# A ring of 23 experts' weights in place of 11, and expert buffers placed on the dispatch's row buffers

## The chip, the core and the metric

The kernel runs on one core of a Trainium2 chip. The time is device microseconds of one execution; before, the median of three runs is 2205.42 us (2204.11 to 2210.18).

## The reference

One decoder layer in float32 on 4 x 1024 tokens of width 256: a selective scan (state space) layer, cross attention to 64 keys, and a mixture of 64 experts, 8 of them chosen per token, with a shared expert beside them. The part that matters here:

```python
topk_idx, w = _route(xf, router_w, e_bias)          # 8 of 64 experts per token
order = jnp.argsort(topk_idx.reshape(-1), stable=True)
sorted_x = xf[order // K]                            # 32768 rows, sorted by expert
g = jax.lax.ragged_dot(sorted_x, gate_w, group_sizes)    # [256, 128] per expert
u = jax.lax.ragged_dot(sorted_x, up_w, group_sizes)
o = jax.lax.ragged_dot(silu(g) * u, down_w, group_sizes) # [128, 256] per expert
routed = zeros.at[order // K].add(o * w)
out = x + shared(xf) + routed
```

The experts draw different numbers of tokens (a bias is added to the scores), so that some own many tiles of 128 rows and some few.

## The kernel before

The stages follow one another: scan, cross attention with the routing and dispatch of rows woven in, routed experts, and a last gather that sums eight rows per token. The dispatch writes each token's normalised row eight times to `d_rows` in HBM, in pages of 128 slots that belong to one expert. The expert stage walks 320 slot tiles in a fixed unrolled order, expert by expert: ScalarE loads a tile of rows eight tiles ahead, TensorE transposes it, multiplies by gate and up, transposes the hidden rows and multiplies by down, and GpSimd scatters the result to `d_outs`. The weights of an expert (192 KB, in two halves) lie in a ring in SBUF. SyncE fills the ring's 11 places during the cross attention, and then loads expert e when the last tile of expert e - 11 is through (`e_dn_ok`); each half waits for the same half of the expert before. TensorE waits for the expert's halves in `e_gate_up`.

Of the kernel before, what the change touches and what calls it, by code (L numbers as in the profile page):

```python
# [24 lines left out]
BATCH, SEQ, D = 4, 1024, 256  # L25
TOKENS = BATCH * SEQ
TILES = TOKENS // P
CHUNK = 512
CHUNKS = TOKENS // CHUNK
PER_SEQ = SEQ // CHUNK  # L30
QT = CHUNK // P
KD = D // P
# [6 lines left out]
EXPERTS, TOPK, GROUPS, TOPG = 64, 8, 8, 4  # L39
EPG = EXPERTS // GROUPS  # L40
HID, SHARED = 128, 512
SG = SHARED // P
SLOT_TILES = TOKENS * TOPK // P + EXPERTS
SLOTS = SLOT_TILES * P
ROW = D + 8
RING = 11
EB = 8
ZEROS = EB
DROWS = 3
# [27 lines left out]
def wait_apart(engine, sem, value, met, count):  # L77


    if isinstance(value, int):  # L80
        wait_from_one(engine, sem, value)
    else:
        value = engine.to_reg(value)
        engine.wait_ge(met, count)
        engine.wait_ge(sem, value)


def wait_from_one(engine, sem, count):

    if not isinstance(count, int) or count > 0:  # L90
        engine.wait_ge(sem, count)
# [45 lines left out]
def decoder_layer(nc, x, w_in, w_xp, chan, w_out, ctx_t, attn_w, attn_b, bv_rows, bo_rows, router_w, e_bias,  # L137
                  sh_gu, sh_dn, experts, ident, before, ones, head_mask, sel_c, before_g, places, spare, tile_no, out):
    stack = ExitStack()
    with stack:  # L140
# [3 lines left out]
        def sem(name):  # L144
            return stack.enter_context(nc.semaphore(name))
# [38 lines left out]
        ar = Arena(arena_t, WORDS)  # L184
# [15 lines left out]
        ar = Arena(arena_t, WORDS)  # L200
# [21 lines left out]
        ar = Arena(arena_t, WORDS)  # L222
# [10 lines left out]
        ar.at = 0  # L233
        r_ring = ar.take(RING, 3 * D)
        ar.at = 0
# [13 lines left out]
        x_on = ar.take(HEADS, HD)  # L249
        x_oT = ar.take(KD, P)  # L250
        x_end = ar.at
        ar.at = RING * 3 * D
        d_xnT1 = ar.take(KD, CHUNK)
        assert ar.at <= x_end
        ar.at = x_end

        s_places = s_ct[:, :, :].rearrange("p j n -> p (j n)")
        r_slot = s_places[:, 0:TILES * TOPK].rearrange("p (j k) -> p j k", k=TOPK)
        r_sloti = s_places[:, TILES * TOPK:].rearrange("p (j k) -> p j k", k=TOPK).bitcast(I32)
        m_mark = ar.at  # L260
        r_xn = ar.take(TILES, D)
        e_end = ar.at
        r_w = ar.take(TILES, EXPERTS)
        r_val = ar.take(TILES, EXPERTS)
        at = ar.at
# [9 lines left out]
        assert ar.at <= s_words  # L275
        ar.at = x_late
        r_gu = ar.take(2, KD, SHARED)
        d_row = [ar.take(TOPK, ROW) for _ in range(DROWS)]
        x_zero = d_row[DROWS - 1]
        assert ZEROS == TOPK  # L280
        d_xnT = (ar.take(KD, CHUNK), d_xnT1)
# [39 lines left out]
        RING_PARTS = slice(0, 3 * D // 2), slice(3 * D // 2, 3 * D)  # L321
# [11 lines left out]
        GB = 4  # L333
        ar.at = s_words
        g_rows = [ar.take(TOPK, D) for _ in range(GB)]


        (ld_spare, ld_a, ld_s, ld_b, ld_r, ld_dn, zeroed, setup, ln_var, sqrt_done, shift_ok, v_step,
# [21 lines left out]
        ld_x = [sem(f"ld_x{i}") for i in range(CHUNKS // 2)]  # L360
        d_idx_ok = [sem(f"d_idx_ok{b}") for b in range(DROWS)]
        d_row_ok = [sem(f"d_row_ok{b}") for b in range(DROWS)]
        d_sent = [sem(f"d_sent{b}") for b in range(DROWS)]
        ld_ring = [sem(f"ld_ring{h}") for h in range(2)]
# [110 lines left out]
        def _(sp):  # L475
# [82 lines left out]
            sp.wait_ge(x_res_ok, TILES)  # L558
            for h, part in enumerate(RING_PARTS):
                sp.dma_start(r_ring[:, 0, part], experts[0][:, part]).then_inc(ld_ring[h], 16)  # L560
            with sp.Fori(1, RING) as e:
                for h, part in enumerate(RING_PARTS):
                    sp.wait_ge(ld_ring[h], e * 16)
                    sp.dma_start(r_ring[:, e, part], experts[e][:, part]).then_inc(ld_ring[h], 16)
# [4 lines left out]
            sp.wait_ge(r_eid_st, 2 * 16)  # L569
            for n, view in enumerate((r_eid, r_row)):  # L570
                sp.dma_start(view, d_eid[n:n + 1, :]).then_inc(r_eid_ld, 16)

            with sp.Fori(RING, EXPERTS) as e:
                done = sp.value_load(r_endi[0:1, bass.ds(e - RING, 1)], min_val=0, max_val=SLOT_TILES)
                for h, part in enumerate(RING_PARTS):
                    wait_apart(sp, ld_ring[h], e * 16, ld_x[0], 2 * 16)
                    if h == 0:
                        sp.wait_ge(e_dn_ok, done)
                    sp.dma_start(r_ring[:, e % RING, part], experts[e][:, part]).then_inc(ld_ring[h], 16)

# [78 lines left out]
        def _(act):  # L659
# [236 lines left out]
            def e_places(t):  # L896

                _, first = nc.values_load_multi_w_load_instructions(
                    r_row[0:1, t:t + 4], engines=(ACT_ENGINE,), min_val=0, max_val=SLOTS - P,
                    skip_runtime_bounds_check_because="r_tables keeps every entry between zero and SLOTS - P")  # L900
                return list(first)
# [1018 lines left out]
```

## Time and profile before

| | before |
|---|---|
| median of 3 runs | 2205.42 us |
| profiled execution | 2210.45 us, span 2208.6 us |
| TensorE busy over the span | 1861.9 us (84%) |
| first gate and up matmul of the expert stage, last one | 1530.4 us, 2075.4 us |
| TensorE busy in 1700 to 1800, 1800 to 1900, 1900 to 2000 us | 98.56, 89.13, 99.55 us |
| granted clock in 1820 to 1830, 1830 to 1840 us | 0.83, 0.66 |
| four half loads of weights in 1821 to 1832 us, issue to landing | 2.65, 2.42, 2.33, 2.53 us |
| SyncE at the ring's loads in 1200 to 2208 us, waiting for a place | 203.7 us in 13 waits |

Times are in microseconds of the profiled execution, counted from the start of its span. PE is TensorE, DVE VectorE, ACT ScalarE, POOL GpSimd; SPq is SyncE's own sequence of instructions, which issues DMAs. The clock is the share of full speed that was granted to TensorE. L1319 is the gate and up matmul, L578 SyncE's wait for a place of the ring, `in_experts` the experts' weights in HBM, and L1330 the down matmul, whose semaphore frees a place.

### The profile page before, as it was taken

The page shows a single profiled execution, that of the slowest core. Times are in us where ns is not written, and L with a number is a line of the kernel's source. Part 1 is how long each engine was busy: PE and PEld are TensorE (multiplying, and loading weights), DVE is VectorE, ACT ScalarE, POOL GpSimd, SP SyncE. Part 2 cuts the span into 40 slices and gives each one's busy share as a digit, 9 for nine tenths or more (in the row PEclk, how much of TensorE's full clock was granted, in tenths as well). Part 3 has the DMA queues.
Part 4 walks back from the last instruction along what each step waited for, and adds up shares of the span by engine and source line. Part 5 has one row for each costly group of instructions (what it writes and reads, how often), then busy time and mean ns, then how long its engine had stood idle before and what let it go on. Part 6 is the DMA issues. An engine that isn't in the chain of part 4 may idle for free.

```text
span 2208.6 us, 39211 instructions
## 1 busy us (share of the span) xinstructions
PE 1861.9 (84%) x9016; PEld 1276.2 (58%) x9016; DVE 1678.8 (76%) x3756; ACT 1189.9 (54%) x2140; POOL 1225.2 (55%) x905
## 2 busy tenths in 40 slices
PE   6994689898988999897998889898999998999600
PEld 2331445565555555565876765555888877888500
DVE  5887899998999999996679974454666665666588
ACT  3577587776777777773667763332333333333200
POOL 0000798787979788781106777764555554555400
PEclk9997799999999999998999989999999999999855
DMA  3335413222131313224992234223776777666487
GB/s 128 137 134 204 131 51 102 77 67 97 49 100 45 99 42 105 95 61 155 340 337 89 100 131 156 101 89 108 221 209 196 206 217 229 185 163 164 172 330 275
DMA packets 176861, 325.63 MB, mean 147 GB/s; under 512 B 22690, under 2 KB 130212, under 8 KB 165668
## 3 DMA queue, kind: packets, MB, share of 16 engines
q1 hardware_dynamic: 97476, 168.14, 23.8%
q10 hardware_dynamic: 51552, 78.65, 12.5%
q0 software_dynamic: 27648, 76.58, 9.3%
q8 instruction: 90, 1.47, 0.3%
q14 instruction: 95, 0.78, 0.1%
HBM read 173.61 MB, written 149.69 MB: 146 GB/s over the span
## 4 chain that ended last, share of the span: by engine, by line
PE 58%; DVE 19%; issue 9%; ACT 6%; DMA 5%; ACTq 1%; POOL 1%; DVEq 1%; POOLq 0%; SPq 0%
PE psum L1319 12%; DVE arena L1475 8%; PE psum L1330 6%; PE psum L1071 6%; PE psum L1038 5%; PE psum L1255 5%; PE psum L1310 3%; DMA arena<-d_outs 3%; PE psum L979 3%; PE psum L1268 3%; DVE arena L1492 2%; PE psum L982 2%; ACT arena L744 2%; PE psum L1087 2%; ACT psum L771 2%
## 5 line engine op out<-in xcount | busy, mean ns | idle before, releaser
L1475 DVE TENSOR_TENSOR_SCAN arena<-psum,arena 128x512 f32<-128x512 f32 x512 | 621.8, 1265 | 36.1 <-ACT psum L771 28.7
L616 POOL TENSOR_TENSOR arena<-arena 128x2048 f32<-128x2048 f32 x128 | 580.4, 4535 | 0.1
L654 POOL DMA_INDIRECT d_outs<-arena x320 | 307.6, 961 | 254.8 <-DVE arena L1817 145.1
L771 ACT ACTIVATE psum<-arena,a_neg 128x512 f32 (+1 forms) x512 | 350.4, 689 | 128.9 <-DVE arena L1475 125.3
L1038 PEld LDWEIGHTS psum<-s_ident,arena 128*128 128x128 f32 x2048 | 243.0, 145 | 301.5 <-ACT arena L744 115.2
L1071 PE MATMUL psum<-arena,s_ident 128*128 128x512 f32 x768 | 405.1, 610 | 0.0
L1038 PE MATMUL psum<-s_ident,arena 128*128 128x128 f32 x2048 | 313.2, 284 | 70.6 <-ACT arena L744 53.5
L1319 PE MATMUL psum<-arena 128*128 x1280 | 334.0, 384 | 12.5 <-issue 5.9
L647 POOL DMA_INDIRECT d_rows<-arena,s_ct x256 | 248.6, 971 | 91.3 <-issue 75.7
L744 ACT ACTIVATE arena<-psum,s_ct 128x512 f32<-128x512 f32 x384 | 259.0, 675 | 46.4 <-PE psum L1038 34.2
L1809 DVE TENSOR_TENSOR arena<-arena,psum 128x128 f32<-128x128 f32 x320 | 91.9, 287 | 198.3 <-ACT arena L915 198.3
L1319 PEld LDWEIGHTS psum<-arena 128*128 128x128 f32 x1280 | 220.8, 193 | 30.8 <-issue 13.8
L915 ACT ACTIVATE arena<-psum 128x128 f32<-128x128 f32 x320 | 88.7, 277 | 240.2 <-PE psum L1319 214.4
L1330 PE MATMUL psum<-arena 128*128 x640 | 194.7, 386 | 0.6
L908 ACT COPY arena<-psum 128x256 f32<-128x256 f32 x320 | 119.0, 372 | 114.8 <-PE psum L1310 105.8
L1817 DVE COPY arena<-psum 128x256 f32<-128x256 f32 x320 | 133.3, 416 | 0.7 <-PE psum L1330 0.7
L1310 PE MATMUL psum<-s_ident,arena 128*128 128x128 f32 x640 | 123.4, 275 | 4.8 <-DMA arena<-d_rows 4.8
L592 POOL MEMSET arena<- 128x128 f32 x1 | 0.2, 204 | 227.2 <-DMA d_delta<-arena 227.2
L1857 DVE SCALAR_TENSOR_TENSOR res<-arena,res 128x256 f32 x256 | 102.7, 478 | 24.5 <-DMA arena<-d_outs 24.5
L1071 PEld LDWEIGHTS psum<-arena,s_ident 128*128 128x128 f32 x768 | 120.0, 197 | 0.8 <-issue 0.5
L1255 PE MATMUL psum<-arena 128*128 128x512 f32 x256 | 116.7, 608 | 1.5 <-ACT arena L864 1.5
L1330 PEld LDWEIGHTS psum<-arena 128*128 128x128 f32 x640 | 97.0, 192 | 28.6 <-issue 5.7
(208 smaller groups left out, 2785.2 us busy)
## 6 DMA issues: line engine op xcount, KB each, us to landing
d_rows<-arena SPq DMA_DIRECT2D x40, 1056.0 KB, 12.3
arena<-d_rows ACTq DMA_DIRECT2D x320, 132.0 KB
arena<-d_bc SPq DMA_DIRECT2D x128, 256.0 KB, 3.3
arena<-d_outs ACTq DMA_DIRECT2D x32, 1024.0 KB, 7.1
arena<-in_experts SPq DMA_DIRECT2D x128, 192.0 KB
arena<-d_delta SPq DMA_DIRECT2D x9, 1024.0 KB, 4.9
arena<-d_xc SPq DMA_DIRECT2D x9, 1024.0 KB, 8.1
arena<-d_sz SPq DMA_DIRECT2D x9, 1024.0 KB, 6.9
```

What stands on the lines that cost most here:

```text
L616: nc.gpsimd.tensor_tensor(c_dbx[:, n % 2, :].rearrange("p (g t) -> p g t", g=DG), c_u[:, c % 2, :].rearrange("p (g t) -> p g t", g=DG), b, ...
L647: pool.indirect_dma_start(d_rows, bass.IndirectOffsetOnAxis(ap=r_sloti[:, j, k:k + 1], axis=0), d_row[b][:, k, :], None).then_inc(d_sent[b ...
L654: pool.indirect_dma_start(d_outs, bass.IndirectOffsetOnAxis(ap=e_idx[b], axis=0), e_o[b], None).then_inc(e_st[b], 16)
L744: nc.scalar.activation(c_hs[:, k % HSRING, :], psum[:, HT + turn_no(c, n, q) % 2, :], ACT.Identity, scale=s_ct[:, bass.ds(c * QT + q, 1), ...
L771: nc.scalar.activation(psum[:, DA + g % DA_BANKS, :], c_delta[:, c % 2, g * CHUNK:(g + 1) * CHUNK], ACT.Exp, scale=a_neg[:, g, n:n + 1]).t ...
L1038: ins = turn(psum[:, HT + turn_no(c, n, q) % 2, g * P:(g + 1) * P], c_h[:, n % HSLOTS, g, q * P:(q + 1) * P], s_ident[:, :])
L1071: mm(psum[:, YT + q, :], s_ident[:, :], c_hs[:, (n * BY_ACT + q) % HSRING, :], start=(n == 0), stop=(n == STATE - 1)).then_inc(c_sum_ok, 1)
L1255: ins = mm(psum[:, 2 + g % 2 * 2 + w, :], r_gu[:, w, kd, g * P:(g + 1) * P], d_xnT[s % 2][:, kd, :], start=(kd == 0), stop=(kd == KD - 1))
L1310: ins = turn(psum[:, t % 2, k * P:(k + 1) * P], e_xs[t % EB][:, k * P:(k + 1) * P], s_ident[:, :])
L1319: ins = mm(psum[:, 2 + t % 2, 0:2 * HID], e_xT[t % 2][:, k, :], r_ring[:, eid[t % 4] % RING, k * D:(k + 1) * D], start=(k == 0), stop=(k = ...
L1330: mm(psum[:, 6 + t % 2, 0:D], e_hT[t % 2], r_ring[:, eid[t % 4] % RING, 2 * D:3 * D], start=True, stop=True).then_inc(e_dn_ok, 1)
L1475: nc.vector.tensor_tensor_scan(c_h[:, n % HSLOTS, g, :], psum[:, DA + g % DA_BANKS, :], c_dbx[:, n % 2, g * CHUNK:(g + 1) * CHUNK], c_carr ...
```

## The change

The ring has 23 places. Places 0 to 10 are filled as before; places 11 to 22 cover SBUF that holds the cross attention's buffers, `d_xnT1` and the normalised rows `r_xn`, and are filled in a second loop, when the transposes and copies that read those have ended. From then on expert e takes the place of expert e - 23. The expert stage's own buffers (`e_xs`, `e_o` and so on) move from where `r_xn` lay to where the dispatch's row buffers `d_row` lie.

```diff
--- before.py
+++ after.py
@@ -43,7 +43,8 @@
 SLOT_TILES = TOKENS * TOPK // P + EXPERTS
 SLOTS = SLOT_TILES * P
 ROW = D + 8
-RING = 11
+RING = 23
+FIRST_RING = 11
 EB = 8
 ZEROS = EB
 DROWS = 3
@@ -249,17 +250,16 @@
         x_on = ar.take(HEADS, HD)
         x_oT = ar.take(KD, P)
         x_end = ar.at
-        ar.at = RING * 3 * D
+        ar.at = FIRST_RING * 3 * D
         d_xnT1 = ar.take(KD, CHUNK)
-        assert ar.at <= x_end
+        assert FIRST_RING * 3 * D <= ar.at <= x_end
         ar.at = x_end
 
         s_places = s_ct[:, :, :].rearrange("p j n -> p (j n)")
         r_slot = s_places[:, 0:TILES * TOPK].rearrange("p (j k) -> p j k", k=TOPK)
         r_sloti = s_places[:, TILES * TOPK:].rearrange("p (j k) -> p j k", k=TOPK).bitcast(I32)
-        m_mark = ar.at
         r_xn = ar.take(TILES, D)
-        e_end = ar.at
+        assert RING * 3 * D <= ar.at
         r_w = ar.take(TILES, EXPERTS)
         r_val = ar.take(TILES, EXPERTS)
         at = ar.at
@@ -275,7 +275,9 @@
         assert ar.at <= s_words
         ar.at = x_late
         r_gu = ar.take(2, KD, SHARED)
+        m_mark = ar.at
         d_row = [ar.take(TOPK, ROW) for _ in range(DROWS)]
+        e_end = ar.at
         x_zero = d_row[DROWS - 1]
         assert ZEROS == TOPK
         d_xnT = (ar.take(KD, CHUNK), d_xnT1)
@@ -333,6 +335,7 @@
         GB = 4
         ar.at = s_words
         g_rows = [ar.take(TOPK, D) for _ in range(GB)]
+        assert ar.at <= e_end - TILES * TOPK
 
 
         (ld_spare, ld_a, ld_s, ld_b, ld_r, ld_dn, zeroed, setup, ln_var, sqrt_done, shift_ok, v_step,
@@ -558,7 +561,7 @@
             sp.wait_ge(x_res_ok, TILES)
             for h, part in enumerate(RING_PARTS):
                 sp.dma_start(r_ring[:, 0, part], experts[0][:, part]).then_inc(ld_ring[h], 16)
-            with sp.Fori(1, RING) as e:
+            with sp.Fori(1, FIRST_RING) as e:
                 for h, part in enumerate(RING_PARTS):
                     sp.wait_ge(ld_ring[h], e * 16)
                     sp.dma_start(r_ring[:, e, part], experts[e][:, part]).then_inc(ld_ring[h], 16)
@@ -569,6 +572,16 @@
             sp.wait_ge(r_eid_st, 2 * 16)
             for n, view in enumerate((r_eid, r_row)):
                 sp.dma_start(view, d_eid[n:n + 1, :]).then_inc(r_eid_ld, 16)
+
+            sp.wait_ge(r_tp_ok, CHUNKS * KD)
+            sp.wait_ge(d_tp_ok, CHUNKS * KD)
+            sp.wait_ge(d_gu_ok, CHUNKS * SG)
+            for b in range(DROWS):
+                sp.wait_ge(d_row_ok[b], (TILES - b + DROWS - 1) // DROWS)
+            with sp.Fori(FIRST_RING, RING) as e:
+                for h, part in enumerate(RING_PARTS):
+                    wait_apart(sp, ld_ring[h], e * 16, ld_x[0], 2 * 16)
+                    sp.dma_start(r_ring[:, e, part], experts[e][:, part]).then_inc(ld_ring[h], 16)
 
             with sp.Fori(RING, EXPERTS) as e:
                 done = sp.value_load(r_endi[0:1, bass.ds(e - RING, 1)], min_val=0, max_val=SLOT_TILES)
```

## Rows read from the trace of the kernel before

**Rows 1.** Timeline of TensorE: start us, us, engine, line, operation, tiles, count [idle before <-releaser].

```profile
1815.20 1.03 PE L1319 MATMUL psum<-arena 128*128 x4
...
1824.85 1.81 PE L1319 MATMUL psum<-arena 128*128 x4 [5.00 <-DMA arena<-in_experts]
...
1833.14 2.07 PE L1319 MATMUL psum<-arena 128*128 x4 [4.99 <-issue]
...
1839.26 1.03 PE L1319 MATMUL psum<-arena 128*128 x4
```

**Rows 2.** SyncE's waits, 1760 to 1860 us: us in total, times, longest us.

```profile
SPq L578 <- PE psum L1330: 37.0, 5, 11.4
```

**Rows 3.** Table of windows: us, engines' busy time, clock, DMA share, GB/s.

```profile
1830.00:1840.00 10.00, 6.86 (x22) 5.43 (x23) 2.23 (x9) 1.30 (x4) 1.43 (x2) 0.66 0.65 183
...
1545.00:1560.00 15.00, 15.00 (x84) 12.68 (x83) 9.73 (x40) 6.20 (x19) 8.86 (x10) 1.00 0.75 234
```

## The prediction

> In the routed experts' stage TensorE sets the pace: one slot tile about every 1.63 us, with the 64 experts' weights streamed through the ring by SyncE. Only at one place does the stream fail. Between the first matmuls of the tile at 1815.20 and of the one at 1839.26, five tiles pass in 24.06 us; at 1.63 us each they should take 8.15. The two long gaps, 5.00 and 4.99 us, end at weight loads, and behind them the same four matmuls take 1.81 and 2.07 us where 1.03 is usual, as the granted clock had fallen to 0.66 [rows 1, 3]. So the starved ring costs about 15.9 us, all of it on the path to the end, since the scatter and the gather follow in order.
>
> The cause is a run of experts with few tiles: each needs two halves loaded one after the other at some 2.6 us, 5.2 us per expert, while one tile lasts 1.63 us. In the 100 us around it SyncE had first stood 37.0 us waiting for a ring place to come free [rows 2]. With 23 places it runs 12 experts further ahead, some 62 us of loading at that pace; that is more than the 10.9 us of gaps, so I expect the stall to vanish.
>
> What is added: 24 half loads in one burst at about 1514 us, lasting near 60 us, beside the first tile loads. The DMA queues were busy 0.75 of the time in 1545 to 1560 while PE never idled [rows 3], and tiles are loaded eight ahead, about 13 us, so this costs 0 to 3 us at the start of the stage. The new places of the expert buffers change no order of work. Sum: 2205.4 - 15.9 + 1 = 2190.5 us.
>
> The strongest way to the other side: the burst delays the first row loads and the scatters so that TensorE starves at the beginning of the stage by more than the 15.9 us, say 25 us, which would end at 2214 us. I predict 2190.5 us, range 2186 to 2202; faster by over 0.3% 0.86, within 0.3% 0.11, slower 0.03.

## The result, and the profile after

The change makes the kernel faster: 2194.28 us, median of 8 runs (2186.53 to 2201.79), against 2209.72 us for the kernel before in its runs taken together with the earlier ones (8 runs, 2204.11 to 2212.97). The ratio is 0.993, with a 95% interval of 0.9913 to 0.9946. The medians differ by 15.4 us, and the interval of the ratio stands for 12 to 19 us. The profiled execution of the changed kernel took 2195.67 us, with a span of 2193.8 us.

The lines of the changed kernel are 13 higher here: L1332 is the gate and up matmul (before L1319), L1338 the transposition of the hidden rows (L1325), L1343 the down matmul (L1330), L591 SyncE's wait for a place of the ring (L578). First, for each kernel, the row of all gate and up matmuls: their shortest, median and longest duration in ns, and when the first and the last one start. The kernel before:

```profile
L1319 PE MATMUL psum<-arena x1280: 379/379/791, 1530.4 to 2075.4; 128*128 x183
```

The changed kernel:

```profile
L1332 PE MATMUL psum<-arena x1280: 379/379/790, 1531.4 to 2060.7; 128*128 x183
```

From the first to the last the stage takes 2075.4 - 1530.4 = 545.0 us before and 2060.7 - 1531.4 = 529.3 us after, 15.7 us less. What follows it, to the end of the span, is 133.2 us before (2208.6 - 2075.4) and 133.1 us after (2193.8 - 2060.7); what precedes it is 1.0 us longer in the second trace. 15.7 + 0.1 - 1.0 = 14.8 us, the whole difference of the two spans.

Inside the stage the place is exact. Engine waits of TensorE from 1540 us to 2100 us in the kernel before (us in total, times, longest us):

```profile
PE psum L1319 <- issue: 5.9, 2, 5.0
PE psum L1319 <- DMA arena<-in_experts: 5.0, 1, 5.0
PE psum L1325 <- DVE arena L1809: 1.3, 1, 1.3
```

and the same view of the changed kernel, where that stretch has one line:

```profile
PE psum L1338 <- DVE arena L1822: 1.5, 1, 1.5
```

The two lines of the gate and up matmul, 10.9 us in three gaps of 0.88, 5.00 and 4.99 us, are gone; a short wait for VectorE that both kernels have stays. Two of the three gaps are put down to "issue", which means that the profile shows no releaser for them. SyncE's own issues tell what it was, since SyncE asks for an expert's second half as soon as that of the expert before has landed. In the kernel before, with the starts of TensorE's matmuls beside them:

```profile
1817.86 0.34 SPq L579 DMA_DIRECT2D arena<-in_experts  x1
1817.87 1.12 PE L1319 MATMUL psum<-arena 128*128 x4 [0.88 <-issue]
...
1824.84 0.34 SPq L579 DMA_DIRECT2D arena<-in_experts  x1
...
1833.13 0.34 SPq L579 DMA_DIRECT2D arena<-in_experts  x1
```

TensorE starts at 1817.87, 1824.85 and 1833.14 us, each time 0.01 us behind SyncE. Both were set going by the same landing, that of the second half of expert 43, 45 and 48: all three gaps are waits for weights.

The windows where the stall was (columns as in [rows 3]) now read, in the changed kernel:

```profile
1820.00:1830.00 10.00, 10.00 (x58) 8.44 (x57) 6.54 (x26) 4.09 (x13) 5.92 (x7) 1.00 0.84 255
1830.00:1840.00 10.00, 10.00 (x56) 8.20 (x55) 6.54 (x26) 3.86 (x13) 5.75 (x6) 1.00 0.87 258
```

TensorE is busy for all of both windows at a granted clock of 1.00 (2.4 GHz), where the second had 6.86 us and 0.66 before [rows 3]. That 0.66 is a mean: in the kernel before the clock was at half, 1.2 GHz, for all of the matmuls right behind the last gap.

```profile
1833.20:1835.00 1.80, 1.80 (x4) 1.34 (x5) 0.00 (x0) 0.00 (x0) 0.00 (x0) 0.50 0.76 196
```

The timeline of TensorE in the changed kernel, where [rows 1] had the gaps:

```profile
1815.72 1.03 PE L1332 MATMUL psum<-arena 128*128 x4
1817.35 1.03 PE L1332 MATMUL psum<-arena 128*128 x4
...
1825.49 1.03 PE L1332 MATMUL psum<-arena 128*128 x4
...
1833.63 1.03 PE L1332 MATMUL psum<-arena 128*128 x4
```

Eleven tiles pass in 17.91 us between the first and the last of these, 1.63 us each. The five tiles that took 24.06 us before start here at 1817.35 us (the 172nd tile of the stage and those behind it, in both kernels) and take 8.14 us: the stall alone was worth 15.9 us.

At the start of the stage, where the burst of 24 half loads runs, the timeline of TensorE in the changed kernel is:

```profile
1529.30 1.32 PE L1323 MATMUL psum<-s_ident,arena 128*128 128x128 f32 x4 [5.46 <-DMA arena<-d_rows]
1531.38 2.07 PE L1332 MATMUL psum<-arena 128*128 x4 [0.76 <-DMA arena<-in_experts]
...
1538.20 1.03 PE L1332 MATMUL psum<-arena 128*128 x4
...
1547.97 1.03 PE L1332 MATMUL psum<-arena 128*128 x4
...
1549.99 1.03 PE L1332 MATMUL psum<-arena 128*128 x4
...
1594.96 1.03 PE L1332 MATMUL psum<-arena 128*128 x4
```

and of the kernel before:

```profile
1519.67 3.19 PE L1268 MATMUL psum<-s_wout,s_win 128*128 128x256 f32 x14
...
1527.64 1.09 PE L1310 MATMUL psum<-s_ident,arena 128*128 128x128 f32 x4 [4.78 <-DMA arena<-d_rows]
...
1530.40 2.07 PE L1319 MATMUL psum<-arena 128*128 x4 [1.67 <-ACT arena L908]
...
1536.66 1.03 PE L1319 MATMUL psum<-arena 128*128 x4
...
1592.27 1.03 PE L1319 MATMUL psum<-arena 128*128 x4
```

The first wait for rows grew from 4.78 to 5.46 us, but the next one shrank from 1.67 to 0.76 us. From the end of the shared expert's last matmul (1519.67 + 3.19 = 1522.86 us, and 1523.84 us after) to the first gate and up matmul there are 7.54 us in both kernels. Behind it the changed kernel is slower for a while. From the fourth gate and up matmul's tile to the 38th it takes 56.76 us (1538.20 to 1594.96), against 55.61 us before (1536.66 to 1592.27): 1.15 us more. One tile takes 2.02 us (1547.97 to 1549.99) in place of 1.63, and three between 1564.65 and 1570.28 us take 5.63 us in place of 4.88, the burst being over by then (expert 23, the first behind it, was asked for at 1559.3 us). The five experiments below, whose burst is of ten half loads at the most, take 55.6 to 55.7 us for these tiles. So the burst, which took the DMA share in 1545 to 1560 us from 0.75 [rows 3] to 0.85, cost about 1.2 us, if all of this is its doing; one execution of each kernel shows it. (The third tile takes 0.55 us more as well, as the clock rose that much later. It did so too with 11 places and no burst, so that isn't counted.) The stretch fell by 15.7 us all the same, and not by 15.9 - 1.15 - 0.55 = 14.2, as slow tiles scattered over the rest of the stage took 1.5 us more in the trace of the kernel before; what makes them slow was not looked into. That window of the changed kernel:

```profile
1545.00:1560.00 15.00, 14.94 (x83) 12.31 (x82) 9.12 (x38) 5.69 (x19) 8.19 (x10) 1.00 0.85 257
```

(The weights are twice as large as the section on the kernel before says: a half is 192 KB, 128 partitions of 384 floats, and an expert 384 KB.)

### The profile page after: what moved, and what is told of

Same layout as the page of the kernel before. It is cut to its first block, busy times and chain, and to the rows that moved or that the text cites. A ratio compares the mean times of both kernels' runs of the same rounds, so it can differ in the third digit from the quotient of the medians.

```text
span 2193.8 us, 39167 instructions
## 1 busy us (share of the span) xinstructions
PE 1862.0 (85%) x9016; PEld 1278.5 (58%) x9016; DVE 1681.2 (77%) x3756; ACT 1190.9 (54%) x2140; POOL 1225.1 (56%) x905
## 4 chain that ended last, share of the span: by engine, by line
PE 59%; DVE 19%; issue 8%; ACT 7%; DMA 4%; DVEq 1%; ACTq 1%; POOL 0%; SPq 0%; POOLq 0%
PE psum L1332 13%; DVE arena L1488 8%; PE psum L1343 6%; PE psum L1084 6%; PE psum L1051 5%; PE psum L1268 4%; PE psum L1323 3%; DMA arena<-d_outs 3%; PE psum L992 3%; PE psum L1281 2%; PE psum L995 2%; DVE arena L1505 2%; ACT arena L757 2%; PE psum L1100 2%; PE psum L1186 2%
## 5 line engine op out<-in xcount | busy, mean ns | idle before, releaser
L1051 PEld LDWEIGHTS psum<-s_ident,arena 128*128 128x128 f32 x2048 | 243.5, 145 | 301.3 <-ACT arena L757 113.3
L1332 PE MATMUL psum<-arena 128*128 x1280 | 331.8, 382 | 0.8 <-DMA arena<-in_experts 0.8
L1332 PEld LDWEIGHTS psum<-arena 128*128 128x128 f32 x1280 | 219.9, 192 | 18.0 <-issue 1.2
L1343 PE MATMUL psum<-arena 128*128 x640 | 193.7, 384 | 0.7
L1323 PEld LDWEIGHTS psum<-s_ident,arena 128*128 128x128 f32 x640 | 90.5, 142 | 38.5 <-DMA arena<-d_rows 6.2
```

Of the source, the lines that this page charges most:

```text
L1051: ins = turn(psum[:, HT + turn_no(c, n, q) % 2, g * P:(g + 1) * P], c_h[:, n % HSLOTS, g, q * P:(q + 1) * P], s_ident[:, :])
L1323: ins = turn(psum[:, t % 2, k * P:(k + 1) * P], e_xs[t % EB][:, k * P:(k + 1) * P], s_ident[:, :])
L1332: ins = mm(psum[:, 2 + t % 2, 0:2 * HID], e_xT[t % 2][:, k, :], r_ring[:, eid[t % 4] % RING, k * D:(k + 1) * D], start=(k == 0), stop=(k = ...
L1343: mm(psum[:, 6 + t % 2, 0:D], e_hT[t % 2], r_ring[:, eid[t % 4] % RING, 2 * D:3 * D], start=True, stop=True).then_inc(e_dn_ok, 1)
```

## Why the stall is at that place

Evaluated with the kernel's inputs, the reference's routing gives the experts these numbers of 128-row tiles:

```
expert   30 31 32 33 34 35 36 37 38 39 40 41 42 43 44 45 46 47 48 49 50 51 52
tiles     6  0  3  0  1  0  0  1  1  2  0  1  1  1  0  1  0  0  4  2 16 14  0
```

Experts 33 to 47 own 9 tiles together, some 15 us of TensorE at 1.63 us a tile, and each of the 15 needs its full weights loaded, the seven with no tile too, since SyncE loads all 64 in turn. In the kernel before, TensorE's last gap of 4.99 us (1828.15 to 1833.14) ends when the weights of expert 48 land. From expert 42 until the stall is over SyncE never waits for a place, only for landings. Counting SyncE's half loads in the trace (the issue of the first half, in us) gives for 11 places:

```
expert    40      41      42      43      44      45      46      47      48      49      50      51
issued  1794.1  1804.1  1808.0  1812.0  1817.1  1821.3  1824.2  1826.9  1829.6  1832.4  1835.0  1837.7
```

The two halves of one expert are in flight together, so that one expert follows the other at one landing, not at two. While TensorE still works (experts 41 to 45) that is 4.3 us an expert, and while it stands or limps (45 to 51) 2.7 us. From 51 to 61, with TensorE at work without a pause, it is 3.9 us again (1837.74 to 1877.01). The windows of the kernel before for these two stretches show the difference in traffic:

```profile
1804.00:1819.00 15.00, 14.12 (x78) 11.61 (x77) 9.44 (x38) 5.57 (x17) 8.88 (x10) 1.00 0.83 245
1821.00:1832.00 11.00, 3.30 (x9) 2.19 (x9) 0.98 (x4) 0.65 (x2) 1.92 (x2) 0.84 0.64 186
```

TensorE's work brings row loads and scatters that share the queues (share 0.83 against 0.64). A stall would then speed its own refill. That the sharing is the cause of 4.3 against 2.7 us is argued from these rows and not tested apart.

The Trainium skill, "SBUF — State Buffer", "The DMA setup-cost knee", gives a transfer about 2 us that don't depend on its size, plus bytes / 436e3 us; for a half of 196,608 bytes that estimate is 2.45 us. The trace agrees where the queues are the least loaded, with 2.33 to 2.65 us from issue to landing in 1821 to 1832 us.

## The experiments

The main theory: all that matters is how many experts SyncE may load ahead of TensorE. Rivals: the place of the buffers in SBUF, and the burst of loads moved to the start of the stage. Each run is read by the same rows: TensorE's gaps at the gate and up matmul near 1820 us, and the stretch from the first to the last of these matmuls. The kernel before ran on the same chips (2208.35 us median of 19 runs for the first four, one run of 2210.89 us for the last).

### Eleven places, with the expert buffers moved

```diff
-RING = 23
+RING = 11
-            with sp.Fori(FIRST_RING, RING) as e:
-                for h, part in enumerate(RING_PARTS):
-                    wait_apart(sp, ld_ring[h], e * 16, ld_x[0], 2 * 16)
-                    sp.dma_start(r_ring[:, e, part], experts[e][:, part]).then_inc(ld_ring[h], 16)
```

> The changed kernel with a ring of 11 places and no second loop of loads; the expert buffers stay on the dispatch's row buffers. Theory (how far SyncE may load ahead is all that matters): the three gaps of TensorE near 1815 to 1835 us return, 0.9 + 5.0 + 5.0 = 10.9 us, and with the slow clock behind them the stretch from first to last gate and up matmul of the expert stage is again 545 us as before; time equal to that of before, ratio 0.998 to 1.002. Rival (the new place of the expert buffers makes the gain): no gaps, 529 us, ratio about 0.993.

Measured: 2207.88 us, ratio to the kernel before 0.9998 (0.9982 to 1.0013). Its timeline of TensorE (the gate and up matmul is L1328 here):

```profile
1815.87 1.03 PE L1328 MATMUL psum<-arena 128*128 x4
...
1822.84 2.07 PE L1328 MATMUL psum<-arena 128*128 x4 [5.19 <-DMA arena<-in_experts]
...
1831.34 2.07 PE L1328 MATMUL psum<-arena 128*128 x4 [5.06 <-issue]
```

The gaps are back, 5.19 + 5.06 = 10.25 us, and so are the matmuls at half clock behind them; the stretch is 2073.6 - 1530.1 = 543.5 us. The buffers' new place is worth nothing that these runs can tell (0.2% either way): it only makes room.

### Twenty-three places, with the lead kept at eleven

```diff
-            with sp.Fori(FIRST_RING, RING) as e:
-                for h, part in enumerate(RING_PARTS):
-                    wait_apart(sp, ld_ring[h], e * 16, ld_x[0], 2 * 16)
-                    sp.dma_start(r_ring[:, e, part], experts[e][:, part]).then_inc(ld_ring[h], 16)
-            with sp.Fori(RING, EXPERTS) as e:
-                done = sp.value_load(r_endi[0:1, bass.ds(e - RING, 1)], min_val=0, max_val=SLOT_TILES)
+            with sp.Fori(FIRST_RING, EXPERTS) as e:
+                done = sp.value_load(r_endi[0:1, bass.ds(e - FIRST_RING, 1)], min_val=0, max_val=SLOT_TILES)
```

> The changed kernel with all 23 places and the new place of the buffers, but from expert 11 on SyncE loads expert e only when expert e - 11 is through, as before. Theory: a place more without a lead brings nothing; gaps of 10.9 us in all near 1815 to 1835 us, 545 us from first to last gate and up matmul. Rival (where the weights lie in SBUF, or that a load no longer goes to a place just read): no gaps, 529 us.

Measured, in one run: 2208.59 us, stretch 2074.8 - 1528.0 = 546.8 us. Its timeline of TensorE:

```profile
1822.83 2.07 PE L1328 MATMUL psum<-arena 128*128 x4 [5.88 <-issue]
...
1831.44 2.07 PE L1328 MATMUL psum<-arena 128*128 x4 [5.06 <-issue]
```

Gaps of 10.94 us, as expected. SBUF was spent on 23 places and nothing was gained: the permission to load early is what counts, not where the weights lie.

### Twelve places

```diff
-RING = 23
+RING = 12
```

> The changed kernel with 12 places, so one expert of lead more than before. Theory of the lead: around the stall one expert's weights arrive every 2.6 to 4 us (two halves in flight at a time), so one place more takes about 3 to 4 us off the 10.9 us of gaps: 7 to 8 us remain, and the stretch is 538 to 542 us. Rival (the gain comes from the burst of 24 half loads at the stage's start, which takes load off the queues later): one place more shifts one twelfth of the burst and brings 1 us of the 15.7.

Measured, in one run: 2200.21 us, stretch 2065.9 - 1524.8 = 541.1 us. Its timeline of TensorE:

```profile
1811.69 1.03 PE L1332 MATMUL psum<-arena 128*128 x4
...
1816.04 1.94 PE L1332 MATMUL psum<-arena 128*128 x4 [2.55 <-issue]
...
1824.97 2.07 PE L1332 MATMUL psum<-arena 128*128 x4 [5.50 <-DMA arena<-in_experts]
```

Gaps of 8.05 us, and a stretch 3.9 us shorter than before: one place takes a quarter of the gain, not a twelfth. Burst size does not explain that. It is one run, and the two runs with a lead of 11 above spread the stretch from 543.5 to 546.8 us, so the quarter is rough. (The whole span is shorter by more, because all that precedes the stage ended sooner in this execution, 1524.8 against 1530.4 us; the stretch is the fair reading.)

### Fourteen places

```diff
-RING = 23
+RING = 14
```

> The changed kernel with 14 places, three experts of lead more than before. Theory of the lead: at 2.6 to 4 us per expert three places take 8 to 11 us off the gaps, so 0 to 3 us of gaps remain and nearly the whole gain is there: 529 to 533 us from first to last gate and up matmul, ratio 0.992 to 0.996. Had the prediction's 5.2 us per expert been right, 15 us of lead, no gap at all. Rival (the burst of 24 half loads): three twelfths of the gain, 4 us, ratio about 0.998.

Measured: 2200.75 us, ratio 0.9961 (0.9944 to 0.9978), stretch 2065.5 - 1529.5 = 536.0 us. Its timeline of TensorE:

```profile
1817.24 1.03 PE L1332 MATMUL psum<-arena 128*128 x4
...
1824.06 2.07 PE L1332 MATMUL psum<-arena 128*128 x4 [5.02 <-DMA arena<-in_experts]
...
1827.41 1.70 PE L1332 MATMUL psum<-arena 128*128 x4
```

That misses the expectation: 5.0 us of gap are left, not 0 to 3, the stretch is 3 us above the expected range, and the ratio is just past the end of its range. The rival's 4 us are missed too, since the stretch fell by 9.0. What was wrong is the thing the lead was set against. It must cover not the gaps but the lateness of expert 48's weights. Its tile started at 1833.14 us before; at 1.63 us a tile after the one at 1815.20 it would have started three tiles later, at 1820.1 us, so it was 13.0 us late, of which 10.9 us show as gaps. The rest is hidden in matmuls at half clock between them. With 12 places it is 10.0 us late (1824.97 against 1811.69 + 2 x 1.63), with 14 places 5.2 us (1824.06 against 1817.24 + 1.63): some 2.6 us a place. Expert 48's first half was asked for at 1819.7 us against 1829.6, which is 3.0 us a place when both are counted from the stage's start.

### Sixteen places

```diff
-RING = 23
+RING = 16
```

> The changed kernel with 16 places. With 14 places the weights of expert 48, for which TensorE stood 5.0 us, were asked for at 1819.7 us against 1829.6 us with 11, some 3 us earlier per place. Theory of the lead: two places more bring them about 6 us earlier, so 0 to 1 us of gap is left between 1800 and 1900 us, and 529 to 531 us pass from first to last gate and up matmul of the stage. Rival (each place is worth less than the last, because loads asked for earlier meet busier queues, and only the burst at the stage's start ends the stall): 2 us of gap or more, 532 us or more.

Measured, in one run: 2191.24 us. The waits of TensorE from 1560 to 2060 us:

```profile
PE psum L1338 <- DVE arena L1822: 1.3, 2, 0.8
PE psum L1343 <- DVE arena L1830: 0.2, 1, 0.2
```

and its windows:

```profile
1810.00:1820.00 10.00, 9.94 (x54) 7.86 (x53) 6.69 (x27) 3.79 (x12) 5.44 (x6) 1.00 0.86 257
1820.00:1830.00 10.00, 10.00 (x57) 8.41 (x56) 6.53 (x26) 3.90 (x12) 5.97 (x7) 1.00 0.82 245
```

No gap at the gate and up matmul, and a stretch of 2056.1 - 1525.8 = 530.3 us. Expert 48's first half was asked for at 1808.0 us, counted from the stage's start 4.0 us a place earlier than with 14 places, where 3 were expected. Its weights had all landed by the time that SyncE asked for the second half of expert 49, and its tile started later:

```profile
1815.07 0.34 SPq L592 DMA_DIRECT2D arena<-in_experts  x1
...
1817.48 1.03 PE L1332 MATMUL psum<-arena 128*128 x4
```

That is 2.4 us to spare, after 5.2 us late with 14. The refined theory holds, and the rival (places worth less and less) falls; the two last places were worth 3.8 us each, more than the first three. The kernel with 15 places was not run. All runs together:

```
places (lead)                 gaps at gate and up, us   stretch, us
11, before                    10.9                      545.0
11, buffers moved             10.3                      543.5
23, lead kept at 11           10.9                      546.8
12                             8.1                      541.1
14                             5.0                      536.0
16                             0                        530.3
23, the change                 0                        529.3
```

## Why the prediction was right, and where a step was off

The main cause of the 15.4 us: for a run of experts with few or no rows, TensorE used up the weights faster than they could be loaded with a lead of 11 experts. It stood 10.9 us for them near 1815 to 1835 us, with its clock at half speed around the gaps. A lead of 23 ends that. The stretch from the first to the last gate and up matmul of the expert stage fell from 545.0 to 529.3 us. With 11 places and the buffers moved it was 543.5 us and the kernel's ratio 0.9998 (0.9982 to 1.0013); with 23 places but a lead of 11 it was 546.8 us (one run); with 16 places it was 530.3 us (one run).

- **The stall's price was forecast as 15.9 us,** from five tiles that took 24.06 us at a usual 8.15. Right: in the changed kernel the same five tiles took 8.14 us, 15.9 us less. It was right to price the stretch and not the gaps alone: 10.9 us are gaps and about 5 us are matmuls at half clock. In 1830 to 1840 us the granted clock was 0.66, right behind the last gap (1833.2 to 1835.0 us) 0.50, and four matmuls took 2.07 us in place of 1.03, after TensorE had stood twice for 5 us. The Trainium skill, "TensorE: Matmul & The Clock Gate", "Part 1: The HAM clock gate (the "warmup" mystery)", says that an idle array falls to 1.2 GHz and returns to 2.4 GHz after sustained work; the trace agrees: 0.66 in the window after the gaps, 1.00 with the gaps gone.
- **All of it would reach the end,** because scatter and gather follow in order. Right: from the last gate and up matmul to the end of the span it is 133.2 us before and 133.1 us after.
- **An expert was said to cost 5.2 us of loading, its halves one after the other.** This step failed. Once it has a place, SyncE waits, for each half, only for the same half of the expert before, so the two halves are in flight together. Around the stall one expert came every 2.7 us while TensorE stood and every 4.3 us while it worked. The same step set some 62 us of extra lead, twelve experts at 5.2 us, against the 10.9 us of gaps. The twelve extra experts were in fact asked for in 43 us (1516.2 to 1559.3). And the right counterpart is not the gaps but how late the last starved weights were against a pace of one tile in 1.63 us: 13.0 us. With 14 places a gap of 5.0 us remained, where three experts at 5.2 us would have left none. The lead of the real change was so ample that the error did not show: the weights of expert 48, the last that TensorE had stood for, were asked for at 1764.8 us in place of 1829.6. For a smaller ring the same reasoning would have given a wrong forecast.
- **The burst of loads at the start of the stage was to cost 0 to 3 us, 1 in the sum.** About right: from the fourth to the 38th tile the changed kernel took 56.76 us against 55.61, about 1.2 us more in one execution of each, while the first gate and up matmul came 7.54 us after the shared expert's last matmul in both kernels. The DMA share rose from 0.75 to 0.85 in 1545 to 1560 us, and no wait of TensorE for rows shows there. The strongest way to a slower kernel, a starved TensorE at the start at a price of 25 us, did not come about.
- **The new place of the expert buffers was said to change nothing in the order of work.** No cost or gain of it shows: the ratio is 0.9998 with only that changed.
- **The forecast of 2190.5 us** is 3.8 us below the 2194.28 us measured. The difference lies in the starting point: the gain was subtracted from a median of 2205.42 us of three runs, and the kernel before has a median of 2209.72 us over eight. The forecast gain was 14.9 us, the measured one 15.4 us. That they agree to 0.5 us is in part luck, as the interval of the ratio, 0.9913 to 0.9946, stands for 12 to 19 us.

## What to carry to other kernels

A prefetch ring is sized by its worst run of consumers, not by the average: compare, over each window as long as the ring, the time that the consumer takes with the time that the loads take, and count consumers that use nothing but are loaded all the same. Then size it to the lateness of the last starved load, which is more than the visible gaps, as slow-clock work hides part; here five places more were enough (16, in one run) and twelve were taken. Here seven of the 15 experts at the stall had no rows; leaving out their loads was not tried. When a gap of an engine is priced, take the stretch from its last normal piece before to the first normal one after.

## What the runs showed of the hardware that was not expected

- In the kernel before, a pair of half loads took 2.7 us an expert with TensorE standing (DMA share 0.64, 186 GB/s) and 4.3 us with it working (0.83, 245 GB/s). If the other traffic is the cause, which was not tested apart, a stall repairs part of itself, and a longer ring, which keeps TensorE going, meets the slower pace.
- The first gate and up matmul started at 1530.4, 1530.1 and 1528.0 us with a lead of 11 experts, and at 1531.4, 1529.5, 1525.8 and 1524.8 us with 23, 14, 16 and 12. The spread is there before the longer ring loads anything more: SyncE's first load into the new places went out at 1516.2, 1514.4, 1510.7 and 1509.0 us in these four. Some 6 us of spread before the stage, against 1 to 3 us in the stretch of the stage itself, make a single whole time a weak reading for a change of 15 us. What spreads it was not looked into.
